# Half blocks of z stacked for mixing q and k, weight units in four pieces, and a new order of work on the vector engines

## The chip, the cores and the metric

The kernel runs on one core of a Trainium2 chip. The metric is the device time of one execution in microseconds, lower is better. TensorE (PE) multiplies, VectorE (DVE) and ScalarE (ACT) work on tiles, SyncE (SP) and GpSimd (POOL) issue the transfers. Each engine works through its own instructions in the order in which the program has them; semaphores make one wait for another.

## What is computed

```python
x = x + attn(cond(x, cond_weights, ids), Wqkv, bqkv, Wo, bo)
x = x + ffn(cond2(x, ids, weight), W, b, A, B, gate_w, gate_b)

def cond(x, weights, ids):       # x [128, 64, 1024], weights [16, 64, 64]
    return einsum('bct,bcd->bdt', x, weights[ids])
def attn(x, Wqkv, bqkv, Wo, bo): # one head of 256
    q, k, v = split(einsum('bsc,cf->bsf', x, Wqkv) + bqkv)
    a = softmax(einsum('bqd,bkd->bqk', q, k) / 16)
    return einsum('bqd,dc->bqc', einsum('bqk,bkd->bqd', a, v), Wo) + bo
def cond2(x, ids, weight):       # weight [16, 1024, 1024]
    return einsum('bsi,boi->bso', x, weight[ids])
# ffn: x W^T + b, and of four ranks of x A^T B^T the one that a softmax gate picks
```

All data are float32. The kernel forms each product of two float32 matrices from a high and a low float16 part of each: high by high, high by low, low by high.

## The kernel before

The 128 batches of 64 rows are taken in pairs, so that a pair fills 128 partitions. **Phase A** has 64 steps, one for each pair (`a_step(i, q)`, q = 0 to 3). TensorE's part of a step, in this order: two ks of `z = x Wqkv` of the next pair (`zz(0, 1)`; `z_part`, L1179: for each of 8 ks three products of 2 x 384 columns); the mixing of q and k, where z of this pair is multiplied by the pair's two 64 x 64 matrices that stand as blocks on the diagonal of a 128 x 128 tile (`wch`, `wcl`; `three`, L1136 to L1138: four blocks of 128 columns, three products each, into `qkps`); two more ks; two output products of the pairs before (`oo`, L1136 to L1138 with 256 columns); scores; ks 4 and 5; transposed probabilities (L1231); k 6; the product with the mixing matrix; k 7; the output o. VectorE and ScalarE follow in an order written by hand: ScalarE makes each high half (`z_hi` L689, `mix_hi`, qkh L710, `x_hi` L640), VectorE the low half from it (`z_lo` L932, qkl L954, `mix_lo`, `x_lo` L882), the softmax between the scores and the transpose, and the residual (L925). Before the softmax TensorE has to be handed qkh and qkl, and so on through the step.

Beside that, each step of phase A splits one unit of the conditional weights of cond2 into halves and has them stored in `ws` for phase B: `load_unit` brings 1 MB to `stage[q % 2]`, `unit_hi` (L670) and `unit_lo` (L875) make the halves in pieces of 1024, 512 and 512 columns (`PIECES`), `store_unit` writes them. SyncE does all of these in one order (`body`): for two steps it loads x, issues `load_mix` for two pairs (for each batch a table read `value_load` and a DMA of the batch's two 64 x 64 matrices, L332), then `unit_turn` (store, L357, and load, L352), the store of x, and another `unit_turn`. At the start it loads x and the eight chunks of Wqkv; TensorE waits before step 2 for the four chunks of Wo and the sort of the batches by condition, which GpSimd computes.

**Phase B** goes through the batches sorted by condition, in pairs again. TensorE does four sets of cond2 for a pair (`cond_set`, L1284 with 128 columns and L1286 with 64), a gate for the pair before, and after two pairs the FFN of the group before (`ffn_main` L1315 and L1317, then `ffn_lora` L1324 and L1325). The other engines turn each set into halves (`y_set`), split x of the next pair (`x_hi`, `x_lo`) and compute the gating, which TensorE transposes (L1305). Four last weight units, those of W, are split at the start of B: units 0 and 1 at the end of the first step, 2 and 3 at the end of the second. Two of their loads are issued at the end of A, and part 3 of the conditional weights (`w<-ws`, issued by GpSimd) can be loaded only once Wo is free. TensorE's `cond_set` for a pair waits for the low half of its x.

## Time and profile before

| what | us |
|---|---|
| runs shown | 2283.81, 2286.6, 2287.56 |
| median | 2286.6 |
| the profiled execution | 2283.59 |
| its span, first to last instruction | 2281.9 |
| PE busy in it | 2246.7 (98%) |
| DVE busy | 1236.8 (54%) |
| ACT busy | 953.2 (42%) |

Phase A ends near 800 us and phase B takes the rest. A row in order of time has the start, the length, the engine and its line; x12 says that twelve instructions are merged. The length of a matmul group ends with the draining of its last one, so the start of the next row tells when the engine is free; a wait stands in brackets with what ended it. In a row of busy times each engine's time in that stretch is followed by a count; then stand the granted clock, the share of the DMA engines and GB/s. A row by line has busy time, mean nanoseconds of one and idle time before.

### The profile page before, as it was taken

What the parts mean: (1) busy time and instruction counts of PE and PEld (TensorE: products, weight loads), DVE (VectorE), ACT (ScalarE), POOL (GpSimd) and SP (SyncE); (2) the same over time, 40 slices, a digit from 0 to 9 for tenths busy, and PEclk for the clock granted to TensorE, in tenths of its full rate; (3) what the DMA queues carried; (4) which work ended last, traced back from release to release, by engine and by line L of the source; (5) the groups of instructions that cost most, each with busy time, mean ns of one, the idle gap of its engine ahead of it and who ended that gap; (6) DMA issues with size and microseconds to landing.
All of it is one profiled execution on the core that took longest, in us unless ns stands there. A gap on an engine that the chain in (4) does not pass through costs nothing.

```text
span 2281.9 us, 73807 instructions
## 1 busy us (share of the span) xinstructions
PE 2246.7 (98%) x28506; PEld 1748.9 (77%) x28506; DVE 1236.8 (54%) x3438; ACT 953.2 (42%) x2461; POOL 61.3 (3%) x128
## 2 busy tenths in 40 slices
PE   7999999999999889999999999999999999999998
PEld 4777777777777678887878787878787878787876
DVE  7777777777777754343434444444344444434443
ACT  5776767677767643232322222222222222222221
POOL 4000000000000000000000000000000000000000
PEclk9999999999999999999999999999999999999999
DMA  7668777777677743141214141214225132231303
GB/s 290 249 255 303 272 269 284 272 264 280 245 283 276 271 180 113 44 144 38 93 58 149 39 158 66 76 38 151 74 69 193 39 112 84 103 112 39 131 20 112
DMA packets 108960, 356.46 MB, mean 156 GB/s; under 512 B 27600, under 2 KB 28752, under 8 KB 79184
## 3 DMA queue, kind: packets, MB, share of 16 engines
q1 hardware_dynamic: 98640, 280.89, 34.1%
q0 software_dynamic: 10112, 72.36, 8.5%
q8 instruction: 184, 3.01, 0.5%
q14 instruction: 24, 0.20, 0.0%
HBM read 218.99 MB, written 134.22 MB: 155 GB/s over the span
## 4 chain that ended last, share of the span: by engine, by line
PE 96%; DVE 2%; DMA 1%; ACT 1%; issue 1%; POOL 0%; SPq 0%; DVEq 0%; ACTq 0%; POOLq 0%; PEldq 0%
PE bank L1179 21%; PE bank L1315 19%; PE bank L1284 19%; PE bank L1286 10%; PE bank L1317 10%; PE bank L1136 4%; PE bank L1138 4%; PE bank L1137 4%; PE bank L1297 1%; PE bank L1324 1%; PE bank L1325 1%; PE bank L1299 1%; DMA w<-ws 0%; DVE wf L875 0%; PE bank L1231 0%
## 5 line engine op out<-in xcount | busy, mean ns | idle before, releaser
L1284 PE MATMUL bank<-xs,w 128*128 128x128 f16 x8192 | 625.1, 219 | 3.9 <-DVE xs L882 2.0
L1179 PE MATMUL bank<-w,xs 128*128 128x384 f16 x3072 | 553.2, 327 | 4.4 <-DVE w L895 4.4
L1315 PE MATMUL bank<-y,wf 128*128 128x512 f16 x2048 | 483.8, 379 | 0.8 <-DVE xr L925 0.8
L1284 PEld LDWEIGHTS bank<-xs,w 128*128 128x128 f16 x8192 | 478.2, 98 | 5.8 <-issue 2.4
L763 ACT ACTIVATE zh<-bank 128x256 f32<-128x256 f32 x256 | 97.8, 382 | 777.1 <-PE bank L1286 774.1
L1179 PEld LDWEIGHTS bank<-w,xs 128*128 128x128 f16 x3072 | 290.6, 98 | 165.0 <-issue 2.8
L1286 PE MATMUL bank<-xs,w 128*128 128x64 f16 x8192 | 405.8, 193 | 0.0
L921 DVE SCALAR_TENSOR_TENSOR xr<-bank,xr 128x256 f32 (+1 forms) x256 | 108.6, 424 | 432.7 <-PE bank L1325 387.5
L1315 PEld LDWEIGHTS bank<-y,wf 128*128 128x128 f16 x2048 | 196.9, 98 | 186.6 <-DVE xr L925 1.1
L1286 PEld LDWEIGHTS bank<-xs,w 128*128 128x128 f16 x8192 | 335.9, 98 | 0.0
L1317 PE MATMUL bank<-y,wf 128*128 128x256 f16 x2048 | 265.4, 273 | 0.0
L1317 PEld LDWEIGHTS bank<-y,wf 128*128 128x128 f16 x2048 | 200.5, 98 | 77.7
L925 DVE SCALAR_TENSOR_TENSOR xr<-bank,xr 128x256 f32 (+1 forms) x512 | 216.0, 422 | 48.0 <-PE bank L1138 37.1
L1022 DVE SCALAR_TENSOR_TENSOR zl<-bank,zh 128x256 f32<-128x256 f32 x256 | 107.9, 422 | 244.8 <-ACT zh L763 244.8
L683 ACT ACTIVATE xr<-xr,bias (+1 forms) x512 | 237.7, 502 | 0.0
L765 ACT CAST y<-zl 128x256 f16<-128x256 f32 x256 | 103.7, 405 | 221.6 <-DVE zl L1022 221.6
L882 DVE SCALAR_TENSOR_TENSOR xs<-xr,xs 128x512 f16<-128x512 f16 (+1 forms) x256 | 170.3, 686 | 32.7 <-ACT xs L640 25.3
L1026 DVE TENSOR_TENSOR y<-zl,y 128x256 f16<-128x256 f32 x256 | 108.9, 425 | 120.5 <-ACT y L765 120.5
L875 DVE SCALAR_TENSOR_TENSOR wf<-stage,wf 128x512 f16<-128x512 f32 (+1 forms) x204 | 170.2, 864 | 1.3 <-ACT wf L670 1.3
L670 ACT ACTIVATE wf<-stage 128x512 f16<-128x512 f32 (+1 forms) x204 | 151.1, 784 | 0.0
L640 ACT ACTIVATE xs<-xr 128x512 f16 (+1 forms) x256 | 145.8, 616 | 4.5 <-DMA xr<-x_in 4.5
L1136 PE MATMUL bank<-oh,w 128*128 128x256 f16 x512 | 139.6, 273 | 2.6 <-DVE ol L995 1.4
(158 smaller groups left out, 2083.9 us busy)
## 6 DMA issues: line engine op xcount, KB each, us to landing
stage<-w_in SPq DMA_DIRECT2D x68, 1024.0 KB, 8.8
w<-ws POOLq DMA_DIRECT2D x68, 1024.0 KB, 6.1
ws<-wf SPq DMA_DIRECT2D x64, 1024.0 KB, 6.9
out<-xr SPq DMA_DIRECT2D x128, 256.0 KB, 2.3
xr<-x_in SPq DMA_DIRECT2D x31, 1024.0 KB, 8.0
x<-xr SPq DMA_DIRECT2D x31, 1024.0 KB, 4.4
xr<-x SPq DMA_DIRECT2D x124, 256.0 KB, 3.5
wcf<-wc_in SPq DMA_DIRECT2D x128, 32.0 KB, 4.5
```

The source lines that it names most:

```text
L640: last = nc.scalar.activation(split_view(q, b, 0), batch_view(i, q, b), Copy, scale=SX)
L670: nc.scalar.activation(unit_halves(q, final)[0][:, lo:hi], stage[:, q % 2, lo:hi], Copy, scale=SW).then_inc(s_wuh, 1)
L683: nc.scalar.activation(ring, ring, Iden, bias=bias[:, b0 + m:b0 + m + 1]).then_inc(s_ft, 1)
L875: v.scalar_tensor_tensor(out=low[:, lo:hi], in0=stage[:, q % 2, lo:hi], scalar=SW, in1=high[:, lo:hi], op0=ALU.mult, op1=ALU.subtract).the ...
L882: e = v.scalar_tensor_tensor(out=split_view(q, b, 1), in0=batch_view(i, q, b), scalar=SX, in1=split_view(q, b, 0), op0=ALU.mult, op1=ALU.s ...
L925: v.scalar_tensor_tensor(out=ring, in0=src[m % 2][:, 0:2 * P].rearrange("p (b s) -> p b s", b=4), scalar=scale, in1=ring, op0=ALU.mult, op ...
L1136: mm(dst, ah, bh, start=(k == 0), stop=False)
L1179: e = mm(zps[q % 2][h][:, 0:384], lhs, rhs[:, k, h * 384:(h + 1) * 384], start=(k == 0 and lhs is a and rhs is wq_h), stop=(k == K - 1 and ...
L1284: mm(both, hi[:, k, c], x_k, start=(k == 0), stop=False)
L1286: e = mm(y_m[:, at], lo[:, k, c], x_pair[:, k, at], start=False, stop=(k == K - 1))
L1315: mm(fps[m % 2][:, :], wf_h[:, k, c], yhl[:, u, k, :], start=(k == 0), stop=False)
L1317: mm(fps[m % 2][:, 0:2 * P], wf_l[:, k, c], yh[:, u, k, :], start=False, stop=False)
```

## The change

z of a pair is kept in a new tile `zs` for q and k: for batch b the 64 partitions of b hold its high half and the other 64 its low half. The mixing weights of a batch are loaded on both halves of the partitions (a second DMA for each batch, `again`). One matmul of 64 columns over 128 partitions then gives high and low of z with the weight's high half, a second one with its low half: 2 batches x 4 blocks x 2 = 16 matmuls of 64 columns instead of 12 of 128. The product low by low is added by this. v of z keeps its own halves `zvh`, `zvl`. The columns of z are divided 512 and 256 instead of 384 and 384; the blocks of k take the bank of z of the same pair. ScalarE and VectorE make z's halves in three instructions instead of two, with a semaphore for each. qkh is handed over by pairs of blocks.

A unit has four pieces of 512. One is done before qkh, two or one behind it, and the rest around the softmax; the residual, bias and x pieces move behind them. At the start the second half of the first x is loaded after all of Wqkv and the mixing weights, and TensorE's wait for Wo and the sort stands at the first output product. At the start of B, units 0 and 1 are split in the first step between the first and second `y_set`, and units 2 and 3 at its end; the x split of the next pair stands behind the chunks ag and bl. The last store is cut in three. ScalarE's first step of phase B changes as the diff shows it for VectorE.

```diff
@@ -41,8 +41,9 @@
 TS = 4
-PIECES = ((0, T), (T, T + T // 2), (T + T // 2, 2 * T))
+PIECES = tuple((n, n + T // 2) for n in range(0, PART * T, T // 2))
 NPC = len(PIECES)
+TAIL = ((0, 4), (4, 6), (6, 8))
@@ -202,7 +203,8 @@
         zps = [[bank[0], bank[1]], [bank[2], bank[3]]]
-        qkps, chps, wops = bank[4], bank[5], [bank[6], bank[7]]
+        ZCOLS = ((0, 2 * DH), (2 * DH, 3 * DH))
+        qps, kps, chps, wops = bank[4], [bank[0], bank[2]], bank[5], [bank[6], bank[7]]
         c2ps, fps, gps, trps = bank[0:4], [bank[4], bank[5]], bank[6], bank[7]
@@ -260,6 +262,10 @@
+        def qk_block(r, c):
+
+            return qps[:, c * P:(c + 1) * P] if c < 2 else kps[r][:, (c - 2) * P:(c - 1) * P]
+
         def unit_halves(q, final):
@@ -330,6 +336,9 @@
                     sp.dma_start(dst, src).then_inc(s_wc[n], 16)
+                    again = wcf[(1 - b) * S:(2 - b) * S, n, b * S:(b + 1) * S]
+                    sp.dma_start(again, wc_in[bass.ds(e, 1), :, 0, :].rearrange("a c d -> (a c) d")
+                                 ).then_inc(s_wc[n], 16)
@@ -382,13 +391,13 @@
                 load_chunk(n)
-            sp.dma_start(group_cols(0, PT2, PT2), x_in[0, :, PT2:GR]).then_inc(s_x[0], 16)
             sp.wait_ge(s_ids, 32)
             sp.wait_ge(s_zero, 1)
             load_chunk(5)
             load_mix(0, 0)
             for n in range(6, K):
                 load_chunk(n)
+            sp.dma_start(group_cols(0, PT2, PT2), x_in[0, :, PT2:GR]).then_inc(s_x[0], 16)
             load_mix(0, 1)
@@ -482,9 +491,14 @@
             body_b(IB - 1, last=True)
-            store_out(IB - 1, 1)
-            for u in range(2):
-                sp.wait_ge(s_out[u], 64 * IB)
+            rs = batches(IB - 1, 1)
+            for lo, hi in TAIL:
+                sp.wait_ge(s_res, FA + 16 * IB - K + hi)
+                for b, r in enumerate(rs):
+                    sp.dma_start(out[bass.ds(r, 1), :, lo * S:hi * S].rearrange("a p n -> (a p) n"),
+                                 group_cols(GB - 1, b * BT + lo * S, (hi - lo) * S)).then_inc(s_out[1], 16)
+            sp.wait_ge(s_out[0], 64 * IB)
+            sp.wait_ge(s_out[1], 64 * (IB - 1 + len(TAIL)))
@@ -685,10 +697,12 @@
                 wait(act, s_z, i, 4, q + 1)
-                for h in range(2):
-                    e = nc.scalar.activation(zh[:, q % 2, h * 384:(h + 1) * 384], zps[q % 2][h][:, 0:384], Copy,
-                                             scale=SZ / (SX * SW))
-                e.then_inc(s_zh, 1)
+                for b in range(2):
+                    at = slice(b * S, (b + 1) * S)
+                    nc.scalar.activation(zs[at, q % 2, b, :], zps[q % 2][0][at, :], Copy,
+                                         scale=SZ / (SX * SW)).then_inc(s_zh, 1)
+                nc.scalar.activation(zvh[:, q % 2, :], zps[q % 2][1][:, 0:DH], Copy,
+                                     scale=SZ / (SX * SW)).then_inc(s_zh, 1)
@@ -704,33 +718,43 @@
                 else:
-                    unit_hi(i, q, (0, 1))
+                    unit_hi(i, q, (0,))
+                    oo(0)
                 wait(act, s_qk, i, 4, q + 1)
                 for c in range(4):
-                    e = nc.scalar.activation(qkh[:, c, :], qkps[:, c * P:(c + 1) * P], Iden, bias=biasq[:, c:c + 1])
-                e.then_inc(s_qkh, 1)
+                    e = nc.scalar.activation(qkh[:, c, :], qk_block(q % 2, c), Iden, bias=biasq[:, c:c + 1])
+                    if c % 2 == 1:
+                        e.then_inc(s_qkh, 1)
                 if not end:
                     mix_hi(i, q + 1)
-                unit_hi(i, q, (0,) if end else (2,))
-                oo(1 if end else 0)
+                unit_hi(i, q, (0,) if end else (1, 2))
+                if end:
+                    oo(1)
                 wait(act, s_sm, i, 4, q + 1)
                 nc.scalar.activation(ex[:, :], sm[:, :], ACT.Exp, bias=soft[:, 0:1], scale=-1.0,
                                      accum_out=soft[:, 1:2]).then_inc(s_e, 1)
+                if end:
+                    oo(2)
+                else:
+                    unit_hi(i, q, (3,))
                 if not (last and q >= 2):
                     x_hi(i, q + 2)
-                oo(2 if end else 1)
                 wait(act, s_t, i, 4, q + 1)
                 nc.scalar.copy(pth[:, :], chps[:, 0:P]).then_inc(s_pth, 1)
                 if end:
-                    unit_hi(i, q, (1,))
-                oo(3 if end else 2)
+                    unit_hi(i, q, (1, 2))
+                if end:
+                    oo(3)
+                else:
+                    oo(1)
+                    oo(2)
                 wait(act, s_u, i, 4, q + 1)
                 nc.scalar.activation(uh[:, :], chps[:, 0:P], Copy, scale=SU / (SC * SP)).then_inc(s_uh, 1)
                 if end:
-                    unit_hi(i, q, (2,))
+                    unit_hi(i, q, (3,))
                 else:
+                    oo(3)
                     z_hi(i, q + 1)
-                    oo(3)
                 wait(act, s_o, i, 4, q + 1)
@@ -926,13 +951,16 @@
             def z_lo(i, q):
-                wait(dve, s_zh, i, 4, q + 1)
-                for h in range(2):
-                    c = slice(h * 384, (h + 1) * 384)
-                    e = v.scalar_tensor_tensor(out=zl[:, q % 2, c], in0=zps[q % 2][h][:, 0:384],
-                                               scalar=SZ / (SX * SW), in1=zh[:, q % 2, c], op0=ALU.mult,
-                                               op1=ALU.subtract)
-                e.then_inc(s_zl, 1)
+                for b in range(2):
+                    wait(dve, s_zh, i, 12, 3 * q + b + 1)
+                    at, other = slice(b * S, (b + 1) * S), slice((1 - b) * S, (2 - b) * S)
+                    v.scalar_tensor_tensor(out=zs[other, q % 2, b, :], in0=zps[q % 2][0][at, :],
+                                           scalar=SZ / (SX * SW), in1=zs[at, q % 2, b, :], op0=ALU.mult,
+                                           op1=ALU.subtract).then_inc(s_zl, 1)
+                wait(dve, s_zh, i, 12, 3 * q + 3)
+                v.scalar_tensor_tensor(out=zvl[:, q % 2, :], in0=zps[q % 2][1][:, 0:DH],
+                                       scalar=SZ / (SX * SW), in1=zvh[:, q % 2, :], op0=ALU.mult,
+                                       op1=ALU.subtract).then_inc(s_zl, 1)
@@ -948,10 +976,10 @@
                 else:
-                    unit_lo(i, q, (0, 1))
-                wait(dve, s_qkh, i, 4, q + 1)
+                    unit_lo(i, q, (0,))
                 for c in range(4):
-                    e = v.scalar_tensor_tensor(out=qkl[:, c, :], in0=qkps[:, c * P:(c + 1) * P],
+                    wait(dve, s_qkh, i, 8, 2 * q + c // 2 + 1)
+                    e = v.scalar_tensor_tensor(out=qkl[:, c, :], in0=qk_block(q % 2, c),
                                                scalar=biasq[:, c:c + 1], in1=qkh[:, c, :], op0=ALU.add,
@@ -966,27 +994,33 @@
                                        accum_out=soft[:, 0:1]).then_inc(s_sm, 1)
+                if not end:
+                    unit_lo(i, q, (1,))
                 wait(dve, s_e, i, 4, q + 1)
                 v.reciprocal(soft[:, 2:3], soft[:, 1:2]).then_inc(s_r, 1)
                 wait(dve, s_r, i, 4, q + 1)
                 v.tensor_scalar(pn[:, :], ex[:, :], soft[:, 2:3], SP, ALU.mult, ALU.mult).then_inc(s_p, 1)
-                if not end:
-                    unit_lo(i, q, (2,))
-                if not (last and q >= 2):
-                    x_lo(i, q + 2, 0)
-                oo(2 if end else 1)
+                if end:
+                    oo(2)
+                else:
+                    unit_lo(i, q, (2, 3))
                 wait(dve, s_pth, i, 4, q + 1)
                 v.tensor_tensor(ptl[:, :], chps[:, 0:P], pth[:, :], ALU.subtract).then_inc(s_ptl, 1)
                 if not (last and q >= 2):
-                    x_lo(i, q + 2, 1)
+                    x_lo(i, q + 2, 0)
                 if end:
-                    unit_lo(i, q, (1,))
-                oo(3 if end else 2)
+                    unit_lo(i, q, (1, 2))
+                    oo(3)
+                else:
+                    oo(1)
+                    oo(2)
                 wait(dve, s_uh, i, 4, q + 1)
                 v.scalar_tensor_tensor(out=ul[:, :], in0=chps[:, 0:P], scalar=SU / (SC * SP), in1=uh[:, :],
                                        op0=ALU.mult, op1=ALU.subtract).then_inc(s_ul, 1)
+                if not (last and q >= 2):
+                    x_lo(i, q + 2, 1)
                 if end:
-                    unit_lo(i, q, (2,))
+                    unit_lo(i, q, (3,))
                 else:
@@ -1092,19 +1126,22 @@
                     gating(pi, pu, 1)
+                if first and q == 0:
+                    for n in range(2):
+                        unit_lo(IA, n, range(NPC), n)
                 y_set(i, q, 1)
+                if first and q == 0:
+                    chunk_lo(K + 4)
+                    chunk_lo(K + 5)
                 if j == 0 and before:
                     gating(pi, pu, 2)
                 if not (last and q == 3):
                     for b in range(2):
                         x_lo(i, q + 1, b, phase_b=True)
-                if first and q == 0:
-                    chunk_lo(K + 4)
-                    chunk_lo(K + 5)
                 y_set(i, q, 2)
                 y_set(i, q, 3)
-                if first and q < 2:
-                    for n in range(2 * q, 2 * q + 2):
+                if first and q == 0:
+                    for n in range(2, 4):
                         unit_lo(IA, n, range(NPC), n)
@@ -1169,14 +1206,14 @@
                     wait(pe, s_xl, i, 4, q + 1)
-                    wait(pe, s_zl, i, 4, q - 1)
+                    wait(pe, s_zl, i, 12, 3 * (q - 1))
                 for k in ks:
                     if start_up:
                         pe.wait_ge(s_wl, k + 1)
                     a, b = xs[:, q % 2, k, 0:P], xs[:, q % 2, k, P:2 * P]
                     for lhs, rhs in ((a, wq_h), (a, wq_l), (b, wq_h)):
-                        for h in range(2):
-                            e = mm(zps[q % 2][h][:, 0:384], lhs, rhs[:, k, h * 384:(h + 1) * 384],
+                        for h, (lo, hi) in enumerate(ZCOLS):
+                            e = mm(zps[q % 2][h][:, 0:hi - lo], lhs, rhs[:, k, lo:hi],
                                    start=(k == 0 and lhs is a and rhs is wq_h),
@@ -1185,6 +1222,9 @@
                 wait(pe, s_ol, i, 4, 2 * u + 2)
+                if isinstance(i, int) and i == 0 and u == 0 and 0 in ms:
+                    pe.wait_ge(s_wl, K + 4)
+                    pe.wait_ge(s_sort, S_SEGMENTS + 1)
                 for m in ms:
@@ -1209,11 +1249,14 @@
-                wait(pe, s_zl, i, 4, q + 1)
                 wait(pe, s_wcl, i, 4, q + 1)
-                for c in range(4):
-                    d = slice(c * P, (c + 1) * P)
-                    e = three(qkps[:, d], [(zh[:, r, d], zl[:, r, d], wch[:, r, 0:P], wcl[:, r, 0:P])])
+                wait(pe, s_zl, i, 12, 3 * q + 2)
+                for b in range(2):
+                    at = slice(b * S, (b + 1) * S)
+                    for c in range(4):
+                        dst, z_c = qk_block(r, c)[:, at], zs[:, r, b, c * P:(c + 1) * P]
+                        mm(dst, z_c, wch[:, r, at], start=True, stop=False)
+                        e = mm(dst, z_c, wcl[:, r, at], start=False, stop=True)
                 e.then_inc(s_qk, 1)
@@ -1239,9 +1282,10 @@
                 wait(pe, s_ul, i, 4, q + 1)
+                wait(pe, s_zl, i, 12, 3 * q + 3)
                 for c in range(2):
-                    d = slice(2 * DH + c * P, 2 * DH + (c + 1) * P)
-                    e = three(chps[:, c * P:(c + 1) * P], [(zh[:, r, d], zl[:, r, d], uh[:, :], ul[:, :])])
+                    d = slice(c * P, (c + 1) * P)
+                    e = three(chps[:, d], [(zvh[:, r, d], zvl[:, r, d], uh[:, :], ul[:, :])])
                 e.then_inc(s_o, 1)
```

TensorE, the mixing in the first step of phase A (`wch` and `wcl` are halves of the mixing weights). Before and, in the second fence, now:

```order
L1179 MATMUL bank<-w,xs 128x384 x12
L1136 MATMUL bank<-wch,zh 128x128
L1137 MATMUL bank<-wcl,zh 128x128
L1138 MATMUL bank<-wch,zl 128x128
```

```order
L1216 MATMUL bank<-w,xs 128x512
L1216 MATMUL bank<-w,xs 128x256
L1258 MATMUL bank<-wch,zs 128x64
L1259 MATMUL bank<-wcl,zs 128x64
```

The three rows of the mixing stood four times; the two rows now stand eight times, with 64 columns. The row ahead of them, z of the next pair, is now alternately 512 and 256 wide.

VectorE, the first step of phase B from the second y_set on, before:

```order
L1022 SCALAR_TENSOR_TENSOR zl<-bank,zh 128x256
L1026 TENSOR_TENSOR y<-zl,y 128x2x128
L882 SCALAR_TENSOR_TENSOR xs<-xr,xs 128x8x64 x2
L895 SCALAR_TENSOR_TENSOR ag<-wf,ag 128x8x68
L895 SCALAR_TENSOR_TENSOR bl_l<-wf,bl_h 128x1024
L1022 SCALAR_TENSOR_TENSOR zl<-bank,zh 128x256
L1026 TENSOR_TENSOR y<-zl,y 128x2x128
L1022 SCALAR_TENSOR_TENSOR zl<-bank,zh 128x256
L1026 TENSOR_TENSOR y<-zl,y 128x2x128
L875 SCALAR_TENSOR_TENSOR wf<-stage,wf 128x1024
L875 SCALAR_TENSOR_TENSOR wf<-stage,wf 128x512 x2
```

And now from the first y_set on:

```order
L1056 SCALAR_TENSOR_TENSOR zs<-bank,zs 128x256
L1060 TENSOR_TENSOR y<-zs,y 128x2x128
L902 SCALAR_TENSOR_TENSOR wf<-stage,wf 128x512 x8
L1056 SCALAR_TENSOR_TENSOR zs<-bank,zs 128x256
L1060 TENSOR_TENSOR y<-zs,y 128x2x128
L922 SCALAR_TENSOR_TENSOR ag<-wf,ag 128x8x68
L922 SCALAR_TENSOR_TENSOR bl_l<-wf,bl_h 128x1024
L909 SCALAR_TENSOR_TENSOR xs<-xr,xs 128x8x64 x2
L1056 SCALAR_TENSOR_TENSOR zs<-bank,zs 128x256
```

The row `zl<-bank` (now `zs<-bank`) with the one behind it is a y_set. The eight rows of units 0 and 1 stood behind the fourth y_set and now stand behind the first; x of the next pair (`xs<-xr`), which stood right behind the second, now stands behind them and the two chunks.

## Rows read from the trace of the kernel before

**Rows 1.** Busy times in 100 us of phase A.

```profile
100.00:200.00 100.00, 100.00 (x833) 71.64 (x831) 76.94 (x202) 70.23 (x183) 0.80 (x1) 1.00 0.77 281
```

**Rows 2.** Order of time, TensorE, one step of phase A: start us, us, engine, line.

```profile
299.81 2.11 PE L1179 MATMUL bank<-w,xs 128*128 128x384 f16 x12
...
301.76 0.22 PE L1136 MATMUL bank<-wch,zh 128*128 128x128 f16 x1
...
302.43 2.11 PE L1179 MATMUL bank<-w,xs 128*128 128x384 f16 x12
...
305.03 0.22 PE L1136 MATMUL bank<-qkh 128*128 128x128 f16 x1
...
311.84 0.65 PE L1179 MATMUL bank<-w,xs 128*128 128x384 f16 x3
```

**Rows 3.** Order of time, TensorE, phase B.

```profile
1200.88 0.40 PE L1286 MATMUL bank<-xs,w 128*128 128x64 f16 x8
1201.11 0.61 PE L1284 MATMUL bank<-xs,w 128*128 128x128 f16 x8
...
1207.34 1.89 PE L1315 MATMUL bank<-y,wf 128*128 128x512 f16 x8
```

**Rows 4.** Order of time, ScalarE and VectorE, the same step of phase A.

```profile
311.05 0.87 ACT L689 ACTIVATE zh<-bank 128x384 f16<-128x384 f32 x2 [0.70 <-PE bank L1179]
...
312.71 1.59 ACT L670 ACTIVATE wf<-stage 128x1024 f16<-128x1024 f32 x2
...
303.80 1.13 DVE L954 SCALAR_TENSOR_TENSOR qkl<-bank,biasq,qkh 128x128 f16<-128x128 f32 x4 [0.20 <-ACT qkh L710]
...
311.96 1.02 DVE L932 SCALAR_TENSOR_TENSOR zl<-bank,zh 128x384 f16<-128x384 f32 x2 [1.25 <-ACT zh L689]
```

**Rows 5.** VectorE by line; SyncE in order of time; landing of the load at 350.88.

```profile
L875 DVE SCALAR_TENSOR_TENSOR wf<-stage,wf 128x512 f16<-128x512 f32 x118 | 80.7, 684 | 0.0
...
296.92 4.92 SPq L332 DMA_DIRECT2D wcf<-wc_in  x4
...
302.74 0.35 SPq L352 DMA_DIRECT2D stage<-w_in  x1
...
812.96 1.98 SPq L445 DMA_DIRECT2D xr<-x  x4
...
stage<-w_in SPq DMA_DIRECT2D x1, 1024.0 KB, 6.8
```

**Rows 6.** Start of A: TensorE's waits until 40, and its order of time.

```profile
PE bank L1136 <- DVE qkl L954: 0.9, 2, 0.4
...
10.56 10.45 PE L1179 MATMUL bank<-w,xs 128*128 128x384 f16 x48 [2.08 <-DVE w L895]
...
32.70 0.38 PE L1157 MATMUL bank<-wf,cols 128*1 128x128 f32 x2 [0.48 <-POOL wf L555]
...
47.02 0.82 PE L1179 MATMUL bank<-w,xs 128*128 128x384 f16 x4 [2.28 <-DVE w L895]
```

**Rows 7.** Start of B: order of time, landing of the load at 792.05, busy times.

```profile
810.14 0.62 PE L1284 MATMUL bank<-xs,w 128*128 128x128 f16 x8 [1.80 <-DMA w<-ws]
...
808.17 1.29 DVE L882 SCALAR_TENSOR_TENSOR xs<-xr,xs 128x512 f16<-128x512 f32 x2 [0.69 <-ACT xs L640]
...
815.41 4.76 DVE L875 SCALAR_TENSOR_TENSOR wf<-stage,wf 128x1024 f16<-128x1024 f32 x6 [0.53 <-ACT wf L670]
...
stage<-w_in SPq DMA_DIRECT2D x1, 1024.0 KB, 18.2
...
776.00:811.00 35.00, 26.48 (x364) 21.48 (x363) 20.40 (x50) 18.50 (x46) 4.28 (x8) 1.00 0.99 370
800.00:850.00 50.00, 44.64 (x862) 40.21 (x863) 30.53 (x72) 23.40 (x52) 0.01 (x1) 1.00 0.54 194
```

**Rows 8.** TensorE's last matmul, and the clock 3.2 us later.

```profile
2275.47 0.27 PE L1325 MATMUL bank<-mT,bl_l 128*128 128x256 f16 x1
...
2278.60:2278.80 0.20, 0.00 (x0) 0.00 (x0) 0.00 (x0) 0.00 (x0) 0.00 (x0) 0.68 1.01 389
```

41 lines of the change are left out of this document (19 added, 22 removed).

## The prediction

> **What bounds the kernel now.** I read the stretches first, then TensorE's own order of time, then what is late on the engines that serve it. In a stretch of 100 us of phase A, TensorE is busy for 100.00 us and VectorE for 76.94 [rows 1]: there the time is the sum of TensorE's columns, and another engine matters only if it gets late. One step (a pair of batches) lasts 12.03 us, from 299.81 to 311.84 [rows 2]; in it the mixing of q and k is the 0.67 us from 301.76 to 302.43. TensorE waits only at three ends: at the start of A (2.28 us at 47.02 and shorter waits [rows 6]), at the end of A, and at the start of phase B: in the 50 us from 800 to 850 it is busy for 44.64, so 5.4 us idle, 1.80 of them at 810.14 [rows 7].
>
> **The mixing, 64 times.** Twelve matmuls of 128 columns go, 0.67 us or 0.056 each [rows 2]. Sixteen of 64 columns come; eight such with eight different weights take 0.23 us, 1200.88 to 1201.11 [rows 3], so sixteen take 0.47. Gain 0.20 us x 64 = **12.8 us**, all of it on TensorE's path. The new split of z, 512 and 256 columns for twice 384, keeps the 48 matmuls of a step and their columns. Twelve of 384 take 1.95 us and show 2.11, 0.16 of it drain; eight of 512 show 1.89 [rows 2, 3], hence 1.73: 0.423 ns for a column in both. Nothing.
>
> **What must hide it.** The high and low halves of z now come as two blocks of 512 columns on 64 partitions and one of 256. No row has this form; a block of 512 lies between the 0.55 us of 384 columns on VectorE (1.02 for two [rows 4]) and the 0.68 of 512 from SBUF [rows 5], and I take the upper one, as it is the same width. The low halves then cost 0.68 x 2 + 0.42 against 1.02 for two that overlap by 0.08, some 0.6 more with overlaps; ScalarE's high halves likewise 0.5 to 0.6 more than 0.87 [rows 4]. Four unit pieces of 512 add 0.14 on VectorE. So VectorE goes from 9.3 to about 10.1 us in a step of 11.83: 85%, covered. In order of time, from ScalarE's start at 311.05 [rows 4]: both blocks that the mixing needs are low by 313.0, the mixing is asked for at 313.8 (12.03 after 301.76). ScalarE then reaches the unit piece at 312.83 instead of 312.71, does 512 columns and one bias and is idle for 0.6 us before qkh can start. qkl ends at 304.93 now, 0.10 before the scores start at 305.03 [rows 2, 4]. The change puts a shorter piece ahead of it and releases it by pairs: it ends about 0.7 before the scores. The other hand-overs (probabilities 1.0, transposed probabilities 0.8, the second x half 0.5) keep cover too. Without cover each microsecond late is a microsecond in each of 60 steps.
>
> **SyncE's queue.** Each pair gets two more small DMAs (the second copy of the mixing weights), so four stand ahead of the unit's store and load that close every second step. Four issues with table reads take 4.92 us, 1.23 each; four with addresses alone take 1.98, 0.50 each; a plain one 0.35 [rows 5]. The copy reads no table, so it is nearest to the 0.50, and I take 0.6: 2.4 us in two steps, bounds 1.4 and 4.9. Now the load is issued at 302.74; the one in the same place two turns on lands after 6.8 us, so this one is due at 309.5; the unit is wanted at 312.71 [rows 4, 5]. After, it lands at 309.5 + 2.4 + 0.4 (the last residual, which starts the queue's chain, stands behind a longer z_lo) = 312.3; it is wanted at 312.83 less two shorter mixings, 312.4. Behind that are 0.6 us of idle ScalarE and 0.7 before the scores. Cost nothing, up to four issues of 3.8 us, 0.95 each. POOL's queue gets nothing new.
>
> **The start of A.** The wait of 2.28 us at 47.02 for the last chunk of Wo is moved behind 4.4 us of other matmuls and is then met. The waits for qkl, two of them 0.9 together [rows 6], shrink to about 0.1 each, those for ptl by a third. But in step 0 this buys nothing: TensorE waits at 32.70 for POOL's sort [rows 6], whose chain is fed by a VectorE copy that now stands behind a z_lo 0.35 us longer. The x half now loaded behind the chunks has until 21, where the first z ends (10.56 + 10.45 [rows 6]). Net 2.3 + 0.5 (step 1) + 0.4 - 0.3: **2.9 us** less, bounds 1 and 3.5. At the end of A an idle 0.4 us before the last scores but one goes. The rest of that end, 1 us shorter by smaller unit pieces, I count at nothing: the DMA engines are full there (share 0.99 from 776 to 811 [rows 7]), and part 3 of the conditional weights, for which TensorE waits at 810.14, lands when the volume ahead of it has passed.
>
> **The start of B.** This is where the change costs. Its first pair now has both vector engines do weight units 0 and 1 between the first and second y_set, ahead of the x split of the second pair. Unit 1 is issued at 792.05 and lands 18.2 us later, at 810.3 [rows 7]. Until then both engines stand, in order. From there: four high pieces of 0.54, the last low one to 813.5, the y_set (0.4 + 0.4 + 0.4 + 0.4) to 814.8, chunks ag and bl to 817.1, x low to 818.3. TensorE wants that x at 812.9 (810.14 plus one set of 2.72). It stands **5.5 us**, where now the x is low at 809.5 (808.17 and 1.29 [rows 7]). The third pair's x comes 0.8 late. In return the 4.76 us of low pieces that begin at 815.41 and the like block one step later no longer delay the gating, and what TensorE idles from 800 to 850 beside the 1.80, 3.6 us and 0.3 of drain that counts as busy, goes. Net 5.5 + 0.8 - 3.9 = 2.4 worse. And a stand of 5.5 us lets the clock fall: after the last matmul, 2275.47, the granted clock is full until 2278.7 and half from there [rows 8], so 3.2 us idle did it. Getting back to full speed costs what it costs at the kernel's start: there 48 matmuls of z take 10.45 us [rows 6] where four times twelve take 7.8, so 2.6 us, 0.8 of them under the third pair's wait. Sum **4.2 us** worse, bounds 0 and 6.
>
> **The tail.** The last store is 256 KB in four DMAs instead of 1 MB in four. The four issues at about 0.5 each stay; the landing behind them is at best 0.4 shorter. I take 0.3 less, bounds +0.3 and -0.6.
>
> **Sum.** -12.8 - 2.9 - 0.4 + 4.2 - 0.3 = -12.2 us. The profiled execution took 2283.6 us (span 2281.9), so it would take 2271.4. The median of the runs shown is 2286.6, 3.0 above that execution; on its scale I say **2274.4**.
>
> **Rivals.**
> The start of B is harmless: unit 1 lands some 3 us sooner, since stores ahead of it are issued earlier, or the clock stays up. For it: the issue times do move. Against: the engines are full from 776 on. It gives back 2 to 4 us: 2271.
> The vector engines take half of the mixing's gain: a chain that I count as covered by 0.5 us is late by 0.1 in each step. For it: the cover of qkl is 0.10 today. 0.1 x 60 = 6: 2280. If they take all of it, 0.2 x 60 = 12: 2287, no change.
> SyncE's queue decides, the one on the slower side: if a copy costs as much as an issue with a table read, 1.23, four make 4.9 us, the load lands 1.1 us after the last harmless moment, and every second step stands for that: 31 x 1.1 = 34, 2308. It begins to cost at 0.95 for a copy and has eaten the whole gain at 1.05 (0.4 us in each of 31); the row without table reads (0.50) speaks against.
> The weight loads set the pace of short matmuls: sixteen of 64 columns cost like sixteen of 128, 0.89 us, 0.22 more than now. Then the first term is +14 instead of -12.8: 2301. Against it stands the row with eight in 0.23 us.
> The last one is what the Trainium skill says, in "TensorE: Matmul & The Clock Gate", section "Back-to-back issue gap": the spacing in a stream of loads and matmuls is set by both, about 81 ns at 128 columns. By it, sixteen would cost 1.30 us against 0.97, +21 us over 64 steps. This trace has 56 ns at 128 columns and 29 at 64, so the rule does not hold here as it stands.
>
> **How the numbers follow.** Forecast 0.57; harmless start of B 0.14; half eaten 0.11; all eaten 0.09; queue 0.05; weight loads 0.04. The first three are faster by more than 0.2% (4.6 us, about what a measurement of this kernel can tell from no change): 0.82. All eaten is the same: 0.09. The last two are slower: 0.09. The range is 2268 to 2284. Below, from 2274.4, stand the bounds of the start and the tail (0.9) and of B (4.2), and a median that can lie 1 lower. Above, the bounds are 2.5 (start and tail) and 1.8 (B), and the half-eaten case with them ends at 2284. Outside are the last three cases, 0.18.
>
> **What would show it.** Right: steps of phase A 11.83 us apart, the mixing 0.47 long; qkl over before the scores; no TensorE wait at the first out products; a wait of 4 to 6 us for x low ahead of the second pair in B, with half clock behind it; no wait for the gating there. Wrong: steps of 12 us with idle time ahead of the scores, laid on qkl or on a unit piece that waits for its DMA (the queue), or mixing matmuls more than 30 ns apart (weight loads).

## The result, and the profile after

| | before | changed |
|---|---|---|
| median of all runs, us | 2286.3 | 2282.4 |
| ratio to before, 95% interval | | 0.9985 (0.9979 to 0.9991) |
| profiled execution, us (span) | 2283.6 (2281.9) | 2282.3 (2280.7) |

The forecast was 12 us faster and the kernel is 4 us faster by the medians, 1.3 by the two profiled executions (the one of before lies 2.7 below its median, so the two scales differ by that). 2282.4 lies near the upper end of the stated range (2268 to 2284), but the gain is a third of the forecast one. The interval excludes 1 and reaches 0.9979: the kernel is a little faster, by about as much as the prediction's bound for no change (0.2%, 4.6 us). One of the nineteen runs of the changed kernel (2315.3 us) fell in a slower state of the chip and is left out of the ratio.

The mixing and the step are what was predicted. Changed kernel, TensorE in order of time (start us, us, engine, line): the first mixing product of a step and what follows the sixteenth, then one marker of two steps that follow each other, the transposition of the probabilities.

```profile
302.32 0.19 PE L1258 MATMUL bank<-wch,zs 128*128 128x64 f16 x1
...
302.79 2.11 PE L1216 MATMUL bank<-w,xs 128*128 128x512 f16 x12
...
524.72 0.27 PE L1274 MATMUL bank<-ident,pn 128*128 128x128 f32 x1
...
536.55 0.27 PE L1274 MATMUL bank<-ident,pn 128*128 128x128 f32 x1
```

Sixteen products take 0.47 us where twelve took 0.67 [rows 2], and the step is 11.83 us for 12.03. But the same 100 us of phase A that were full before [rows 1] now have 2.2 us of idle TensorE. Changed kernel, busy times by stretch (PE, PEld, DVE, ACT, POOL with instructions, granted clock, DMA share, GB/s):

```profile
28.00:34.00 6.00, 3.98 (x29) 2.12 (x27) 5.85 (x13) 5.54 (x15) 5.30 (x9) 1.00 0.83 296
34.00:41.00 7.00, 6.95 (x52) 3.81 (x52) 2.22 (x6) 0.84 (x4) 3.42 (x13) 0.52 0.97 353
...
100.00:200.00 100.00, 97.83 (x858) 69.73 (x857) 83.22 (x217) 77.16 (x199) 0.80 (x1) 1.00 0.77 283
788.00:792.00 4.00, 4.00 (x23) 2.96 (x22) 1.18 (x3) 3.41 (x8) 0.00 (x0) 0.57 0.96 287
...
811.00:819.00 8.00, 5.19 (x66) 5.22 (x67) 3.97 (x7) 3.13 (x9) 0.00 (x0) 0.57 0.97 359
800.00:850.00 50.00, 43.55 (x796) 39.62 (x794) 30.82 (x76) 24.19 (x56) 0.00 (x0) 0.93 0.44 161
```

Three stretches run at a mean of 0.52 to 0.57 of the clock (full is the level of 2.4 GHz, half that of 1.2). Before, the clock was full from 15.6 us, in the middle of the first z (there the products of 384 columns go from 0.32 to 0.16 us apart), to past the last matmul [rows 8]. And the waits of TensorE, changed kernel, grouped (waited for: us in total, times, longest us), until 60, from 100 to 420, and from 795 to 850:

```profile
PE bank L1194 <- POOL wf L569: 1.9, 1, 1.9
...
PE bank L1274 <- DVE pn L1002: 6.4, 4, 2.2
...
PE bank L1326 <- DVE xs L909: 7.8, 3, 5.0
PE bank L1326 <- DMA w<-ws: 0.5, 1, 0.5
```

The second row is the surprise: four waits for the softmax's product, which end at 117.5, 213.6, 310.0 and 406.3 us. They make their steps 2.3, 1.4, 1.6 and 1.7 us longer than 11.83. The third is the one the prediction named, with 5.0 us where it said 5.5.

**Where the time went.** The traces cut at five markers, each the start of a matmul: the transposition of the probabilities in the 7th and in the 62nd step, the first conditional product of phase B, the fifth feed-forward block (its 33rd product of 512 columns), and the last matmul. The kernels of the experiments stand here too, since most verdicts are read from this table (us).

| kernel | to 7th step | 7th to 62nd | end of A | start of B | rest of B | tail |
|---|---|---|---|---|---|---|
| before | 103.35 | 662.01 | 34.64 | 63.29 | 1412.18 | 6.45 |
| changed | 103.32 | 658.07 | 35.66 | 66.45 | 1412.19 | 5.03 |
| no copies | 99.61 | 650.83 | 35.97 | 67.03 | 1412.18 | 5.04 |
| GpSimd later | 100.77 | 651.35 | 35.52 | 66.04 | 1412.19 | 5.03 |
| mixing weights first | 103.77 | 674.70 | 35.77 | 65.36 | 1412.19 | 5.01 |
| copies alone | 104.75 | 662.06 | 37.29 | 63.03 | 1412.19 | 6.06 |
| old vector order | 103.18 | 686.80 | 34.71 | 67.42 | 1412.19 | 5.01 |
| old start of B | 100.30 | 657.79 | 35.79 | 62.55 | 1412.18 | 5.02 |
| sorted lists late | 104.41 | 658.49 | 35.39 | 66.56 | 1412.19 | 5.02 |
| three edits | 101.98 | 651.46 | 35.50 | 62.78 | 1412.19 | 5.02 |
| three edits, third order | 101.50 | 651.05 | 35.21 | 63.91 | 1412.19 | 5.02 |
| the same, one more | 98.39 | 651.37 | 34.32 | 66.16 | 1412.19 | 5.02 |
| three edits, old tail | 102.79 | 651.22 | 34.42 | 63.15 | 1412.18 | 6.06 |

Each row is one trace. Of the difference between the first two rows the mixing is 0.204 us a step (the median step is 12.037 us before and 11.833 now): 7 steps to the first marker, 55 to the second, 2 after it. With it taken out, the terms of the sum are:

| term | predicted | measured in the traces |
|---|---|---|
| mixing | -12.8 | -13.1 |
| start of A | -2.9 | +1.4 |
| phase A between | 0 | +7.3 |
| end of A | -0.4 | +1.4 |
| start of B | +4.2 | +3.2 |
| tail | -0.3 | -1.4 |
| sum | -12.2 | -1.2 |

### The profile page after: what moved, and what is told of

Read it like the earlier page. It is cut to its first block, busy times and chain, and to the rows that moved or that the text cites. A ratio compares the mean times of both kernels' runs of the same rounds, so it can differ in the third digit from the quotient of the medians.

```text
span 2280.7 us, 75135 instructions
## 1 busy us (share of the span) xinstructions
PE 2241.8 (98%) x28762; PEld 1742.7 (76%) x28762; DVE 1288.7 (57%) x3570; ACT 1009.3 (44%) x2593; POOL 60.3 (3%) x128
## 4 chain that ended last, share of the span: by engine, by line
PE 92%; DMA 3%; SPq 1%; DVE 1%; issue 1%; ACT 0%; POOL 0%; DVEq 0%; ACTq 0%; POOLq 0%
PE bank L1326 19%; PE bank L1357 19%; PE bank L1216 19%; PE bank L1328 10%; PE bank L1359 10%; PE bank L1173 3%; PE bank L1175 3%; PE bank L1174 3%; DMA x<-xr 1%; PE bank L1339 1%; PE bank L1367 1%; PE bank L1366 1%; DMA wcf<-wc_in 1%; PE bank L1341 1%; PE bank L1259 1%
## 5 line engine op out<-in xcount | busy, mean ns | idle before, releaser
L1216 PE MATMUL bank<-w,xs 128*128 128x512 f16 (+1 forms) x3072 | 555.8, 328 | 2.2 <-DVE w L922 2.1
L787 ACT ACTIVATE zs<-bank 128x256 f32<-128x256 f32 x256 | 97.9, 382 | 777.4 <-PE bank L1328 774.4
L1056 DVE SCALAR_TENSOR_TENSOR zs<-bank,zs 128x256 f32<-128x256 f32 x256 | 108.1, 422 | 245.0 <-ACT zs L787 245.0
L695 ACT ACTIVATE xr<-xr,bias (+1 forms) x512 | 230.5, 500 | 0.0
L789 ACT CAST y<-zs 128x256 f16<-128x256 f32 x256 | 103.6, 405 | 219.7 <-DVE zs L1056 219.7
L902 DVE SCALAR_TENSOR_TENSOR wf<-stage,wf 128x512 f16<-128x512 f32 x272 | 179.9, 684 | 6.3 <-ACT wf L682 6.1
L1060 DVE TENSOR_TENSOR y<-zs,y 128x256 f16<-128x256 f32 x256 | 108.9, 425 | 120.5 <-ACT y L789 120.5
L682 ACT ACTIVATE wf<-stage 128x512 f16<-128x512 f32 x272 | 162.1, 626 | 8.4 <-DMA stage<-w_in 8.0
```

The source lines that it names most:

```text
L682: nc.scalar.activation(unit_halves(q, final)[0][:, lo:hi], stage[:, q % 2, lo:hi], Copy, scale=SW).then_inc(s_wuh, 1)
L695: nc.scalar.activation(ring, ring, Iden, bias=bias[:, b0 + m:b0 + m + 1]).then_inc(s_ft, 1)
L902: v.scalar_tensor_tensor(out=low[:, lo:hi], in0=stage[:, q % 2, lo:hi], scalar=SW, in1=high[:, lo:hi], op0=ALU.mult, op1=ALU.subtract).the ...
L1216: e = mm(zps[q % 2][h][:, 0:hi - lo], lhs, rhs[:, k, lo:hi], start=(k == 0 and lhs is a and rhs is wq_h), stop=(k == K - 1 and lhs is b))
```

## The four gaps: two queues that meet

Each gap has the same history. Changed kernel, order of time: SyncE's issues for the next pair of steps (L338 the mixing weights, L340 their copy), GpSimd's issue of 1 MB of conditional weights, ScalarE's scaling of the mixing weights, and TensorE:

```profile
105.00 0.64 SPq L338 DMA_DIRECT2D wcf<-wc_in  x1
105.74 0.62 SPq L340 DMA_DIRECT2D wcf<-wc_in  x1
107.24 0.56 SPq L338 DMA_DIRECT2D wcf<-wc_in  x1
107.89 0.55 SPq L340 DMA_DIRECT2D wcf<-wc_in  x1
...
107.22 0.80 POOL L616 DMA_DIRECT2D w<-ws  x1 [66.66 <-PE bank L1216]
...
114.96 0.42 ACT L660 ACTIVATE wch<-wcf 128x256 f16<-128x256 f32 x1 [3.80 <-DMA wcf<-wc_in]
...
117.48 0.33 PE L1274 MATMUL bank<-ident,pn 128*128 128x128 f32 x1 [2.17 <-DVE pn L1002]
```

The last copy is issued 0.67 us behind GpSimd's load. The landing view of that moment says:

```profile
w<-ws POOLq DMA_DIRECT2D x1, 1024.0 KB, 7.4
wcf<-wc_in SPq DMA_DIRECT2D x1, 16.0 KB, 7.0
```

So 16 KB take 7.0 us, nearly as long as the 1 MB beside them (6.3 to 6.5 at the other three places, where the 1 MB takes 6.6 to 6.8). ScalarE stands 3.80 us at the scaling, and in order behind it are two unit pieces and the exponential that VectorE's product is made of.

**Theory**: the copies, issued behind GpSimd's 1 MB, land behind it. **Rival**: the new order on the vector engines is late by itself. Two kernels leave the order alone. (The edits are shown shortened: "..." stands for lines and arguments left out, and what stands behind # is a remark.) One issues the mixing weights ahead of x:

```diff
-    if not last:  wait ...; load_x(i + 1, u)
     for j in range(2):
         q = 2 * u + j
         if not (last and q >= 2):
             load_mix(i, q + 2)
+    if not last:  wait ...; load_x(i + 1, u)
```

> The changed kernel with one edit: SyncE issues the loads of the mixing weights of the next steps ahead of the 1 MB load of x that now stands before them. Theory (copies late): the second pair of loads, doubled by the copies, is issued 0.6 us behind GpSimd's 1 MB load of units at four places (107.9 us and three like it) and lands behind it, so that ScalarE's scaling of the mixing weights starts 3.8 us late and TensorE waits 2.2 us for the softmax's product. With the loads ahead of x they land in time, the four gaps at 117.5, 213.6, 310.0 and 406.3 us go, and the time falls by about 7 us, to about 2275. Rival (the new order on the vector engines makes the product late by itself): the four gaps stay and the time stays within 1 us. A third outcome, x landing late instead, would show new waits on the splits of x after each of these places.

Measured: 2299.4 us, ratio 1.0067 (1.0050 to 1.0084). The four gaps are gone and the kernel is 17 us slower than the changed one: half right, and the number a miss. I had looked for x to be late. It is the unit load, issued 1.3 us behind x, with only the unit's store between. This kernel, ScalarE at a weight unit, the landing of the load for it (issued at 111.86), and TensorE's waits from 60 to 780:

```profile
123.14 0.63 ACT L682 ACTIVATE wf<-stage 128x512 f16<-128x512 f32 x1 [2.33 <-DMA stage<-w_in]
...
stage<-w_in SPq DMA_DIRECT2D x1, 1024.0 KB, 11.3
...
PE bank L1173 <- DVE qkl L982: 20.2, 25, 1.5
```

The load takes 11.3 us with x just ahead of it; in the changed kernel the load of this turn, issued at 114.38 with x 11.7 us ahead, takes 6.8. That is the queue rival of the prediction, on the path it described (unit, qkh, qkl, scores), brought about by another order: 20.2 us in 25 waits.

The other leaves the copies out, so that z's low half times the mixing weights is missing from the result while every product still runs:

```diff
     sp.dma_start(dst, src).then_inc(s_wc[n], 16)
-    again = wcf[(1 - b) * S:(2 - b) * S, n, b * S:(b + 1) * S]
-    sp.dma_start(again, ...).then_inc(s_wc[n], 16)
...
-    wait(act, s_wc[q % 4], i, 64, 64 * (q // 4 + 1))
+    wait(act, s_wc[q % 4], i, 32, 32 * (q // 4 + 1))
```

> The changed kernel without the copies of the mixing weights (the second DMA of each pair), so that the product of z's low half with them is left out of the result, while every matmul and every vector instruction still runs at its place. Theory (copies late): two DMAs fewer per step and 0.65 us less of SyncE's queue for each pair put the last load ahead of GpSimd's 1 MB load again, the four gaps go, and the time falls by about 7 us, to about 2275. Rival (order of the vector engines): no change within 1 us. If this falls and the run with the loads ahead of x does not, it is the bytes or the number of the DMAs and not their place.

Measured: 2274.2 us, ratio 0.9955 (0.9938 to 0.9972). No gap above 0.6 us between the 7th and the 62nd step; that stage falls by 7.2 us. The rival is out. This kernel, the busy times of 100 us:

```profile
100.00:200.00 100.00, 100.00 (x877) 71.42 (x876) 85.15 (x218) 78.86 (x204) 1.34 (x2) 1.00 0.77 288
```

The expectation said that if this run got faster and the one with the loads ahead of x did not, it was the bytes or the number and not the place. That rule does not hold: it looked at the time alone, and in the other run the four gaps went as well, while another wait came.

This doesn't tell whether it was the copies' place against GpSimd or their mere number. So the other party was moved, with SyncE untouched:

```diff
     if n == 0:
-        pool.wait_ge(s_z, PACE * (t + 1))
+        pool.wait_ge(s_z, PACE * (t + 1) + 1)
```

> The changed kernel with the four 1 MB loads of condition weights on GpSimd held back by one step of phase A each (its wait for the count of z products is 9, 17, 25 and 33 where it was 8, 16, 24 and 32). The copies of the mixing weights, their bytes and SyncE's order stay. Theory (two queues meet): the last copy of a pair was issued 0.6 us behind GpSimd's load and landed behind it; one step later no such pair is being issued, so the four gaps at 117.5, 213.6, 310.0 and 406.3 us go and the time falls by 7 to 8 us, to about 2275. Rival (the copies' own number of DMAs is what is late): the gaps stay and the time is within 1 us. Second rival: the collision moves to the unit load or the load of x that is under way one step later, and gaps of 1 to 3 us show in TensorE's waits for the splits of x in the step after.

Measured: 2273.0 us, ratio 0.9947 (0.9932 to 0.9962), the stage 6.7 us shorter. GpSimd's load is now issued at 116.5. Its landing view and ScalarE's scaling, at the place of the first gap:

```profile
wcf<-wc_in SPq DMA_DIRECT2D x1, 16.0 KB, 4.3
...
109.85 0.42 ACT L660 ACTIVATE wch<-wcf 128x256 f16<-128x256 f32 x1 [1.36 <-DMA wcf<-wc_in]
...
100.00:200.00 100.00, 99.66 (x875) 71.28 (x874) 84.67 (x217) 78.50 (x201) 0.80 (x1) 1.00 0.79 287
```

The copy lands in 4.3 us, the wait is 1.36 and costs TensorE nothing: SyncE's order and number of DMAs are the same, only the meeting is gone. The cause of the four gaps is shown. The second rival is there in small: one step, the one that ends at 125.0, is 0.5 us longer, behind a wait of ScalarE of 1.4 us for a unit load that now runs beside GpSimd's. VectorE is busy for 84.7% here, where the prediction said 85.

**Is it the copies alone?** The kernel before, with the copies added into a tile that nothing reads:

```diff
     sp.dma_start(dst, src).then_inc(s_wc[n], 16)
+    again = wcs[(1 - b) * S:(2 - b) * S, n, b * S:(b + 1) * S]
+    sp.dma_start(again, ...).then_inc(s_wc[n], 16)
```

> The kernel before with one addition: the second DMA of each batch's mixing weights, as the changed kernel issues it, here into a tile that nothing reads, and ScalarE's scaling waits for it as well. No product, order or piece is changed. Theory (the copies alone bring the four gaps): in the kernel before the last load landed at 111.72 us and the scaling was at 111.74, so there was no cover; with the copies, four gaps of 1.5 to 4 us on TensorE, ended by VectorE's softmax product, beside GpSimd's four loads, the step elsewhere 12.03 us as before, up to 3 us more at the start of phase A, where the same copies stand ahead of the output weights, and 7 to 12 us more in all: 2293 to 2298. Rival (they cost only together with the shorter step or the new order): no gaps and a time within 2 us of the kernel before.

Measured: 2287.2 us, ratio 1.0009 (1.0000 to 1.0019), no gap between the 7th and the 62nd step. My theory missed: alone, the copies cost about 2 us by the ratio, and nothing between the 7th and the 62nd step; in the trace there are 1.4 us more at the start and 2.7 at the end of A. About 1.7 of the 2.7 is not the copies' own: the clock is at half there from 795.0 for 3.4 us, behind the same waits of TensorE (1.0 and 1.4 us) as in the kernel before, which had no fall. This kernel, the issues at the same place:

```profile
107.40 0.56 SPq L333 DMA_DIRECT2D wcf<-wc_in  x1
108.06 0.55 SPq L335 DMA_DIRECT2D wcs<-wc_in  x1
...
108.64 0.80 POOL L606 DMA_DIRECT2D w<-ws  x1 [67.88 <-PE bank L1183]
```

Here the last copy goes 0.58 us *ahead* of GpSimd, and lands after 4.6 us. The table has the same two starts in nine traces, at the first and the second of the four places: the lead of SyncE's last issue for a step over GpSimd's load, how long that issue took to land, and how much longer TensorE's step got (us). An issue is 16 KB with copies, 32 KB without.

| kernel | lead, first place | second | landing, first | second | step longer by |
|---|---|---|---|---|---|
| before | 1.2 | 1.3 | 5.7 | 4.5 | none |
| copies alone | 0.6 | 0.1 | 4.6 | 4.8 | none |
| new order, no copies | 0.4 | 0.5 | 5.3 | 5.3 | none |
| changed: both | -0.7 | -0.7 | 7.0 | 6.3 | 2.3, 1.4 |
| old start of B (both) | -0.6 | -0.6 | 6.5 | 6.5 | 1.7, 1.6 |
| sorted lists late (both) | -1.0 | -0.7 | 6.7 | 6.4 | 2.3, 1.6 |
| old vector order, copies | 0.1 | -0.1 | 4.9 | 5.9 | none, 0.5 |
| mixing weights first | 2.4 | 1.6 | 4.0 | 3.1 | none here |
| GpSimd later | 11.0 | 11.1 | 4.3 | 3.7 | none |

Before, SyncE won the race by 1.2 us. The copies take 0.6 to 1.2 of it, and the new order 0.8; as I read the code, it puts the residual, which starts SyncE's chain, later against GpSimd's count of z products. Either alone leaves SyncE ahead by less than a microsecond or level; together they lose. No term of a sum made part by part can show that.

## What the new vector order is worth

The changed kernel with phase A's order on ScalarE and VectorE, and the three pieces of a unit, as before:

```diff
-    unit_hi(i, q, (0,)); oo(0)            # ahead of qkh
+    unit_hi(i, q, (0, 1))
...
-    unit_hi(i, q, (1, 2))                 # ahead of the exponential
+    unit_hi(i, q, (2,)); oo(0)
...
-    unit_lo(i, q, (0,))                   # ahead of qkl
+    unit_lo(i, q, (0, 1))
```

> The changed kernel with the stacked product, its copies and its start and end, but with phase A's order on both vector engines and the three pieces of a unit as in the kernel before. It tells what the new order is worth. By the sum of the prediction the cover for qkl was only 0.10 us once the product is 0.85 us shorter in its place and the step 0.20 us shorter in all: theory (the new order is needed), qkl or the softmax's product is then late by up to 0.2 us in each step, the step stays near 12.03 us, and the time is 10 to 13 us above the changed kernel, about 2294. Rival (the order is worth nothing): the step is 11.83 us as in the changed kernel, and the time is within 2 us of it, about 2282.

Measured: 2312.7 us, ratio 1.0120 (1.0104 to 1.0135). The direction is right and the size a miss: I had said steps near 12.03 us, and they are 12.46, worse than before the change. This kernel, TensorE's waits from 60 to 780:

```profile
PE bank L1158 <- DVE qkl L973: 26.4, 58, 0.6
```

TensorE stands for qkl in nearly every step. I had counted only the shorter step (0.2) against the cover of 0.10, and left out that z's halves now cost each vector engine 0.6 us more ahead of qkh; 0.6 + 0.2 - 0.1 is 0.7, and the step is 0.63 longer than 11.83. So the change without the new order and the four pieces would have made the kernel 26 us slower than before; with them the step is 11.83. Which of the two does it was not tried apart.

## The start of phase B

```diff
     y_set(i, q, 0)
-    if first and q == 0:  units 0, 1
     y_set(i, q, 1)
-    if first and q == 0:  chunks ag, bl
     x of the next pair
+    if first and q == 0:  chunks ag, bl
     y_set(i, q, 2); y_set(i, q, 3)
-    if first and q == 0:  units 2, 3
+    if first and q < 2:   units 2 * q, 2 * q + 1
```

> The changed kernel with the start of phase B in the order of the kernel before: the four units of weights behind the fourth set of y in the first and the second step, the split of x ahead of the two chunks. Theory (the new order costs a gap): the wait of 5.2 us for the split of x at 813.8 us goes, and with it the fall of the granted clock at 812.2 to 819.0 us, while waits of 2.7 and 0.6 us for units near 839 and 843 us come back, so that the time falls by 3 to 5 us, to about 2278. Rival (a DMA sets the start of phase B, as the wait of 1.8 us at 810 us did before): a gap of about the same sum stays, and the time is within 1 us.

Measured: 2277.6 us, ratio 0.9964 (0.9955 to 0.9974), 4.8 us below the changed kernel; the start of B falls from 66.45 to 62.55 us. In both kernels the wait can be seen. First the changed kernel, VectorE and TensorE in order of time; then the kernel with the old start, its waits of TensorE from 795 to 850:

```profile
806.33 2.50 DVE L902 SCALAR_TENSOR_TENSOR wf<-stage,wf 128x512 f16<-128x512 f32 x4 [2.01 <-ACT wf L682]
...
812.28 1.28 DVE L909 SCALAR_TENSOR_TENSOR xs<-xr,xs 128x512 f16<-128x512 f32 x2
...
813.81 1.01 PE L1326 MATMUL bank<-xs,w 128*128 128x128 f16 x8 [5.01 <-DVE xs L909]
815.06 1.04 PE L1326 MATMUL bank<-xs,w 128*128 128x128 f16 x8
...
819.67 0.61 PE L1326 MATMUL bank<-xs,w 128*128 128x128 f16 x8
```

```profile
PE bank L1341 <- DVE mhl L1113: 2.4, 1, 2.4
PE bank L1320 <- DMA w<-ws: 0.7, 1, 0.7
```

All of B starts 2.95 us sooner here (its first conditional product is at 797.05, 800.00 before). Counted from there, ScalarE takes up unit 1 (at 805.7) 1.7 us sooner than I took it to land and x is low 1.8 us sooner, but TensorE is ready 1.2 us sooner as well, since its wait for conditional weights shrank from 1.80 to 0.5: two misses that nearly cancel leave the wait near the predicted one. Behind it a set of eight products takes 1.01 us until 818 and 0.61 at 819.67: half clock, also predicted. With the old start, the gating's wait of 2.4 us is back and the clock falls for 3.4 us there instead of 6.8: the trade cost 3.9 us in all (62.55 against 66.45), near the 4.2 of the prediction. The first two columns show that 3.0 us of this run's profile have another source, the clock at the start of A.

## The start of A

TensorE's small products of the sorted lists (L1194) wait for GpSimd. They, and VectorE's copy of their result, were moved behind the second step:

```diff
 a_step(0, 0)
-sort_rows()
 a_step(0, 1)
+sort_rows()
 a_step(0, 2)
```

> The changed kernel with TensorE's four small products of the sorted lists, and VectorE's copy of them, moved from behind the first step to behind the second. Theory (the wait on GpSimd costs twice): the gap of 2.1 us at 34.0 us goes, with it the fall of the granted clock to half from 33.9 to 40.8 us, which costs 3.4 us more, and the time falls by about 5 us, to about 2277. Rival A (the clock falls for another reason): only the gap of about 2 us goes, to about 2280, and half clock still shows near 34 us. Rival B (the lists are then late for the first use of what hangs on them): a new wait near 45 to 60 us of 1 to 5 us.

Measured: 2285.0 us, ratio 1.0000 (0.9990 to 1.0010): 2.7 us slower than the changed kernel, where 5 faster was expected. The wait went and a larger one came, with 6.8 us of half clock from 41.8. This kernel, waits of TensorE and of ScalarE from 34 to 48:

```profile
PE bank L1275 <- DVE pn L1002: 4.4, 1, 4.4
...
ACT wch L660 <- DMA wcf<-wc_in: 5.6, 1, 5.6
```

Once more the copies: the last one of the third step's weights is issued at 27.15 us, behind a load of x of 1 MB and others, and lands only at 40.3. This kernel, that issue and its landing:

```profile
27.15 0.55 SPq L340 DMA_DIRECT2D wcf<-wc_in  x1
...
wcf<-wc_in SPq DMA_DIRECT2D x1, 16.0 KB, 13.1
```

The wait on GpSimd had been the cover of this one. The rival of a list that comes late for its readers was wrong too; nobody waited for the lists.

The half clock at 34 us is not a matter of the code alone. Five kernels have the same wait of 1.9 us on GpSimd at 33.1 to 34.1 us. Changed kernel and old start of B, the wait and the stretch that begins with it:

```profile
34.05 0.59 PE L1194 MATMUL bank<-wf,cols 128*1 128x128 f32 x2 [1.90 <-POOL wf L569]
```

```profile
33.82 0.38 PE L1188 MATMUL bank<-wf,cols 128*1 128x128 f32 x2 [1.90 <-POOL wf L569]
...
34.00:41.00 7.00, 7.00 (x75) 4.50 (x74) 4.42 (x14) 3.07 (x10) 3.56 (x13) 1.00 0.95 354
```

In the changed kernel and the one with the mixing weights first the clock fell there to half; in the one without copies, the one with GpSimd later and the one with the old start of B it stayed full. The same code, the same wait. The first column of the table shows the price: 103.3 and 103.8 us with the fall, 99.6 to 100.8 without. Each kernel has one trace, so how often it falls stays open. The change made this wait longer, 1.90 us for 0.48 [rows 6]; the two traces with 0.48, of the kernel before and with the copies alone, have no fall there, which is too few to say that the longer wait is what lets it fall.

## The tail, and a kernel that beats both

Three edits together: GpSimd one step later, the old start of B, and the sorted lists inside the second step behind z's third and fourth part:

```diff
 zz(2, 3)
 oo(0 if more else 1)
+if mid:  mid()                            # sort_rows, in the second step
```

> Three edits of the changed kernel together: GpSimd's loads of condition weights one step later; the start of phase B in the order of the kernel before; TensorE's small products of the sorted lists inside the second step, behind the third and fourth part of z, with VectorE's copy of them behind that step's softmax product. If the causes add up: 2277.6 (measured with the old start of phase B alone) less 7 to 8 for the four gaps, less about 2 for the wait on GpSimd at 34 us, is 2268, and no half clock near 34 us. If the wait on GpSimd was cover for something else, the last 2 us don't come: 2270.

Measured: 2270.6 us, ratio 0.9934 (0.9921 to 0.9948). The upper of the two values: the wait on GpSimd is gone, and its last 2 us did not come, since it was cover again. By the table the third edit was no gain at all: 101.98 us to the seventh step, where GpSimd later alone has 100.77; 3.4 us of half clock from 43.2 are in the 101.98. This kernel, 28 to 60 us:

```profile
ACT wch L660 <- DMA wcf<-wc_in: 4.4, 1, 4.4
...
PE bank L1270 <- DVE pn L999: 2.7, 1, 2.7
```

A third order for the start of B:

```diff
 y_set(i, q, 0)
+if first and q == 0:  unit 0
 y_set(i, q, 1)
 x of the next pair
 if first and q == 0:  chunks ag, bl
 y_set(i, q, 2); y_set(i, q, 3)
+if first and q < 2:   (unit 1), (units 2, 3)
```

> As the run with three edits together, but with a third order for the start of phase B: unit 0 behind the first set of y, the split of x behind the second, unit 1 at the end of the first step, units 2 and 3 at the end of the second. In the run with the old start VectorE was idle for 1.5 us behind the first set and the gating of the first group, 0.2 us behind units 2 and 3, came 2.6 us late for TensorE. Theory: unit 0 fills the idle stretch, costs the split of x 1.0 to 1.5 us and gives the gating 2.4 us; 1 us faster than that run, about 2267. Rival (the split of x is the one that counts): its gap grows to over 2.5 us, and with a fall of the clock the time is 2 to 4 us above that run.

Measured: 2270.5 us, ratio 0.9936 (0.9923 to 0.9950): no difference from the run before it; its start of B is 1.1 us longer (63.91 for 62.78) and other ends shorter by as much. Both theories looked at the wrong party. This kernel, TensorE's waits from 795 to 850:

```profile
PE bank L1346 <- DVE mhl L1115: 2.1, 1, 2.1
PE bank L1325 <- DMA w<-ws: 1.8, 1, 1.8
PE bank L1338 <- DVE y L1059: 1.2, 1, 1.2
```

x is not late at all. The wait ahead of its pair is for conditional weights, and the gating got 0.3 us back (2.1, where the run before has 2.4). Its start of B is the longer one although the run before has 3.4 us of half clock there, behind the gating's wait, and this one none.

Then the first half turn issues its mixing weights ahead of x, in that turn alone:

```diff
+if first and u == 0:
+    for j in range(2):  load_mix(i, j + 2)
 if not last:  wait ...; load_x(i + 1, u)
```

> The run with three edits and the third order for the start of phase B (2270.5 us), with one more: in the first half turn alone SyncE issues the mixing weights of the third and fourth step ahead of the load of x that stood before them. In both runs with three edits ScalarE waited 4.4 us for the copy of the third step's weights at 38 us, and TensorE 2.9 to 3.2 us at 42 us for the softmax's product. Theory: the loads are issued 1 us earlier and ahead of 1 MB, the gap at 42 us goes, 2267 to 2268. Rival (the copy waits for the weights' loads that stand ahead of it as well, and not for x): the gap shrinks by 1 us at most, 2270.

Measured: 2268.2 us, ratio 0.9923 (0.9909 to 0.9936), 18 us below before and 14 below the changed kernel. The gap at 42 us is gone and the seventh step comes 3.1 us sooner (98.39 for 101.50); 2.3 are lost in the start of B, which is 66.16 here for 63.91. They are no new wait but the clock: in this trace it is at half for 3.4 us from 784.7 and again from 825.6, with TensorE busy throughout, which costs 3.4 us. The run before has the same order of B and no fall in that stretch, so the loss need not belong to the edit.

The last store in one part, on the kernel with three edits:

```diff
-for lo, hi in TAIL:  wait for block hi; four stores of blocks lo to hi
+store_out(IB - 1, 1)
```

> The run with three edits together (2270.6 us), but with the one last store of all eight blocks as in the kernel before, in place of the last group's stores in three parts. The prediction gave the parts 0.3 us; the two profiles, from the last matmul to the end of the span, gave 1.4 us (6.45 us before, 5.03 us after). So 2272.0 by the traces, 2270.9 by the prediction.

Measured: 2272.1 us, 1.6 above its base; the ratios (0.9945 and 0.9934) have intervals that overlap. The tail column is the clearer witness, with 1.04 (6.06 for 5.02). So the stores in parts are worth about 1.0 us, and the prediction's 0.3 was too small; of the 1.4 between the two first profiles 0.4 were chance, as the same tail took 6.45 once and 6.06 twice.

## Why the prediction was wrong, step by step

**The mixing: right.** -12.8 was forecast and 13.1 measured; sixteen products of 64 columns take 0.47 us, to the hundredth. The Trainium skill's "TensorE: Matmul & The Clock Gate", section "Back-to-back issue gap", has about 81 ns for a stream of loads and products at 128 columns; this case has 56 ns at 128 (0.67 us for twelve [rows 2]) and 29 at 64, so the rival in which the weight loads set the pace is out.

**What must hide it: right.** 85% for VectorE, qkl over 0.62 us before the scores (0.7 was said), the step 11.83. The old order shows what hung on it.

**SyncE's queue: the step that failed.** I priced a copy at 0.6 us, which is what it takes (0.55 to 0.62 and 0.1 between), followed it to the unit load behind it on the same queue, and found that it lands in time, which it all but does (ScalarE waits for it four times between 60 and 780 us, 0.9 at most, and no wait of TensorE follows). I then wrote that GpSimd's queue gets nothing new, and left it there. But what I had moved by up to 2 us was SyncE's issues against GpSimd's, four times, and the DMA that was asked for last is the copy itself: it was wanted by ScalarE as soon as it could land. I never compared the landing of the mixing weights with their reader: before, they landed at 111.71 and were read at 111.74, behind a wait that was there to see. Kernel before, ScalarE's waits from 60 to 770:

```profile
ACT wch L646 <- DMA wcf<-wc_in: 0.6, 1, 0.6
```

In the changed kernel that row reads 27.4 us in 28 waits from 60 to 780, up to 3.8; those of up to 1.4 cost TensorE nothing, as the run with GpSimd later shows (28 waits, 1.4 at most). Cost 7.3 us, in the forecast at nothing.

**The start of A: the waits right, the clock not foreseen.** Forecast -2.9, measured +1.4. The waits named did shrink (the 2.28 us is gone). GpSimd's chain ended 1.35 us later (33.99 for 32.64), where I had given it 0.3 for a later VectorE copy. Of that 0.48 is the change: from the last product of the first z to this one of the sorted lists it takes 12.50 us in all five kernels with the 1.90 us wait and 12.02 before. The other 0.87 is a first z that got full clock later (16.9 for 15.6) and ended later (21.8 for 21.0); in the kernel with GpSimd later, whose start is the same program, it ended no later than before, so I take this for chance. On the wait of 1.90 us the clock fell. The kernel with the old start of B, the same program up to phase B, had no fall, and there the term is -2.3 with its late first z (0.64) taken out. So the waits gave 2.3 of the forecast 2.9 (its bounds were 1 and 3.5), and the fall took about 2.8 back. The prediction allowed for a fall of the clock only behind the long wait in B; all it had to go by were the 3.2 us of idle at the end [rows 8], and here the clock fell on 1.90.

**The end of A: failed in size.** -0.4 against +1.4. The row from 788 to 792 has the clock at 0.57: 3.4 us at half, which cost 1.7 of the 1.8 us missed. It stands behind two waits of 1.34 and 1.36 us, which were 1.02 and 1.36 before, without a fall. Whether the longer first wait did it isn't shown: of the ten traces with the new vector order eight have a fall at this place and two have none, and of the three with the old order the one with the copies alone has it too, with the shorter waits of before.

**The start of B: right, in part by misses that cancel.** 5.0 us of wait for 5.5, half clock behind it (5.2 us of it with TensorE busy, so 2.6 lost, as forecast), the gating's wait gone, sum 3.2 for 4.2; the old start gives back 3.9. Unit 1 and TensorE were both ready sooner than I had them.

**The tail: right in sign, too small.** 0.3 was forecast and about 1.0 measured.

## What to carry to other kernels

When a change adds work to one queue, list the transfers of *every* queue that are in flight in the same microseconds, and the lead of each over the next; a small load that used to be issued ahead of a 1 MB one on another queue can wait for it when it comes behind (7.0 us for 4.6 here). Look for reads that arrive just as their data lands, also on engines that are far from busy: they are the first to turn into long waits. Here a single row of 0.6 us at the bottom of ScalarE's list of waits was the sign. And a wait on the bounding engine may be another's cover: moving it away gave 0 or less, twice.

## What the runs showed of the hardware

16 KB asked for 0.67 us behind a 1 MB load of another queue took 7.0 us; 0.58 us ahead of it 4.6; with no such load near 4.3. Behind it the table has 5.9 to 7.0 us, ahead of it 3.1 to 5.7. The Trainium skill, "DMA: Bandwidth & Descriptors", section "Queues, rings and completion order", says that each DMA engine takes turns between the queues it has work for, packet by packet; by that a small load would have to share with the 1 MB and not to outwait it. The two measured landings, 7.0 us for the 16 KB and 7.4 for the 1 MB, look like waiting for nearly all of it; how the engines divided themselves was not looked into.

Behind a wait of TensorE of 1.90 us, with the same code of TensorE around it, the granted clock fell to half in two traces of five and stayed full in three; behind a wait of 2.90 us, at 42.5 in the kernel with three edits and the third order, it stayed full, and behind one of 2.66 at the same place in the kernel with three edits, the same program up to phase B, it fell. In the kernel before, a wait of 2.28 us [rows 6] and one of 1.80 [rows 7] had no fall behind them. And the stretch of 1412.19 us in phase B repeats to 0.01 us in the traces of thirteen kernels.
